# Running slot sums of a graph MoE moved into PSUM, and sums made by tensor_reduce

### What is the reference?

```python
h = x @ W_in + b_in
for l in range(3):
    agg = segment_sum(h[src], dst) / deg
    logits = concat([h, agg]) @ router_W[l] + router_b[l]
    vals, idx = top_k(logits, 2)
    gate_dense = zeros_like(logits).at[rows, idx].set(softmax(vals))
    weak = relu(einsum('nh,ehf->nef', agg, weak_W[l]) + weak_b[l])
    sh = relu(einsum('nh,ehf->nef', agg, strong_W1[l]) + strong_b1[l])
    strong = einsum('nef,efh->neh', sh, strong_W2[l]) + strong_b2[l]
    moe = einsum('ne,neh->nh', gate_dense, concat([weak, strong], axis=1))
    h = h + sigmoid(h @ conf_W[l] + conf_b[l]) * moe
out = h @ W_out + b_out
```

### What was edited?

The running sum of a group moves from SBUF to two PSUM banks (`ps_run`): each unit is added with one operand in the SBUF ring and the other, and the output, in PSUM. The first unit is masked by four `tensor_scalar` operations rather than one broadcast product; the mask is worked out once for all groups. The four sums are folded by one `tensor_reduce` in place of two additions and the self-edge's own term is added into the first of them ahead of it; the four weak results are folded by one `tensor_reduce` too. To free the banks, the weak experts have one bank in place of two, and transposes and logits one in place of two (the second half of `agg` goes through a bank of the first strong product). TensorE and ScalarE therefore take the weak experts in halves, laid between the halves of the second strong product, and the last weak result of a team is added in the following step.

```diff
-        ps_weak = [bank("ps_weak_a"), bank("ps_weak_b")]
+        ps_run = ctx.enter_context(nc.psum_tensor("ps_run", [P, SLOTS * H], F32))
+        ps_weak = [bank("ps_weak"), ps_run[:, 2 * H:4 * H]]
...
-                nc.vector.tensor_scalar(from_cur[:], before_cut[:, bass.ds(g, 1), :].rearrange("p a s -> p (a s)"), -1.0, 1.0, ALU.mult, ALU.add)
                 dve.drain()
                 dve.wait_ge(arrived, first + (r + 2))
-                nc.vector.tensor_tensor(wide_s, rows(first), from_cur[:].unsqueeze(2).to_broadcast([P, SLOTS, H]), ALU.mult).then_inc(ring_free, 1)
+                for b in range(SLOTS):
+                    taken = nc.vector.tensor_scalar(sums[:, b, :], slot(first, b), chosen(from_slot, g, b), None, ALU.mult)
+                taken.then_inc(ring_free, 1)
                 with dve.Fori(first + 1, last) as u:
                     dve.drain()
                     dve.wait_ge(arrived, u + (r + 2))
-                    nc.vector.tensor_tensor(wide_s, wide_s, rows(u), ALU.add).then_inc(ring_free, 1)
+                    nc.vector.tensor_tensor(ps_run[:], rows(u), ps_run[:], ALU.add).then_inc(ring_free, 1)
                 dve.drain()
                 dve.wait_ge(arrived, last + (r + 2))
                 for b in range(SLOTS):
-                    nc.vector.scalar_tensor_tensor(wide_s[:, b, :], ring[:, bass.ds((last % UNITS) * SLOTS + b, 1), :].rearrange("p s n -> p (s n)"), before_cut[:, bass.ds(g + 1, 1), b:b + 1].rearrange("p a s -> p (a s)"), wide_s[:, b, :], ALU.mult, ALU.add)
-                dve.drain()
-                nc.vector.tensor_tensor(wide[:, 0:2 * H], wide[:, 0:2 * H], wide[:, 2 * H:4 * H], ALU.add)
-                dve.drain()
-                nc.vector.scalar_tensor_tensor(part[:], h_res[:, bass.ds(g, 1), :].rearrange("p a n -> p (a n)"), self_on[:, bass.ds(g, 1)], wide[:, 0:H], ALU.mult, ALU.add)
-                dve.drain()
-                nc.vector.tensor_tensor(part[:], part[:], wide[:, H:2 * H], ALU.add)
+                    nc.vector.scalar_tensor_tensor(sums[:, b, :], slot(last, b), chosen(before_cut, g + 1, b), sums[:, b, :], ALU.mult, ALU.add)
+                dve.drain()
+                nc.vector.scalar_tensor_tensor(sums[:, 0, :], h_res[:, bass.ds(g, 1), :].rearrange("p a n -> p (a n)"), self_on[:, bass.ds(g, 1)], sums[:, 0, :], ALU.mult, ALU.add)
+                dve.drain()
+                nc.vector.tensor_reduce(part[:], ps_run[:].rearrange("p (s n) -> p n s", n=H), AX.X, ALU.add)
...
             def add_weak(r, q, j, size):
-                nc.vector.tensor_tensor(experts[:, 0:2 * H], experts[:, 0:2 * H], experts[:, 2 * H:4 * H], ALU.add)
-                dve.drain()
-                nc.vector.tensor_tensor(part[:], experts[:, 0:H], experts[:, H:2 * H], ALU.add).then_inc(weak_added, 1 if size == TEAM else TEAM)
+                nc.vector.tensor_reduce(part[:], weak[j % 2][:].rearrange("p e n -> p n e"), AX.X, ALU.add).then_inc(weak_added, 1 if size == TEAM else TEAM)
...
                     if tail:
                         add_strong(r, q - 1, NS - 1, TEAM)
+                        dve.drain()
+                        add_weak(r, q - 1, TEAM - 1, TEAM)
+                        dve.drain().then_inc(h_done, 1)
...
-            def weak_experts(r, q, size, j):
+            def weak_experts(r, q, size, j, x):
                 n = q + r * BATCHES
-                for x in range(2):
-                    w(pe, weak_copied, n * 8 + (2 * j + x - 1 if size == TEAM else 0))
-                    mm(ps_weak[x][:], even_rows[:], wk_parts[:, r, x * 512:(x + 1) * 512], start=True, stop=False)
-                    for k in range(2):
-                        last = mm(ps_weak[x][:], agg_team_t[:, k, j * P:(j + 1) * P], wk_w[:, k, x * 512:(x + 1) * 512], start=False, stop=k == 1)
+                w(pe, weak_copied, n * 8 + (2 * j + x if size == TEAM else TEAM * x))
+                mm(ps_weak[0][:], even_rows[:], wk_parts[:, r, x * 512:(x + 1) * 512], start=True, stop=False)
+                for k in range(2):
+                    last = mm(ps_weak[0][:], agg_team_t[:, k, j * P:(j + 1) * P], wk_w[:, k, x * 512:(x + 1) * 512], start=False, stop=k == 1)
...
                     if tail:
-                        second(r, q - 1, TEAM, NS - 1)
+                        second(r, q - 1, TEAM, NS - 1, (0,))
+                        weak_experts(r, q - 1, TEAM, 3, 1)
+                        second(r, q - 1, TEAM, NS - 1, (1,))
                     turn_agg(r, q, size)
                     router(r, q, size)
                     strong_first(r, q, size, 0)
                     turn_logits(r, q, size)
-                    weak_experts(r, q, size, 0)
...
+                    weak_experts(r, q, size, 0, 0)
+                    strong_first(r, q, size, 1)
+                    second(r, q, size, 0)
+                    weak_experts(r, q, size, 0, 1)
...
+                    strong_first(r, q, size, 2)
+                    if size > 1:
+                        weak_experts(r, q, size, 1, 0)
+                    second(r, q, size, 1)
+                    if size > 1:
+                        weak_experts(r, q, size, 1, 1)
...
```

More of the change, by code:

```diff
@@ L252, in gnn_kernel @@
         ps_tr = bank("ps_tr")
-        ps_sum = bank("ps_sum")
+        ps_sum = ps_run[:, 0:2 * H]
         ps_mo = [ps_gate, ps_moe]
@@ L765, in rows, with slot, chosen @@
                 def rows(u):
-                    return ring[:, bass.ds((u % UNITS) * SLOTS, SLOTS), :]
+                    return ring[:, bass.ds((u % UNITS) * SLOTS, SLOTS), :].rearrange("p s n -> p (s n)")
+                def slot(u, b):
+                    return ring[:, bass.ds((u % UNITS) * SLOTS + b, 1), :].rearrange("p s n -> p (s n)")
+                def chosen(table, at, b):
+                    return table[:, bass.ds(at, 1), b:b + 1].rearrange("p a s -> p (a s)")
                 first, last = all_of * r + c0, all_of * r + c1
-                wide_s = wide.rearrange("p (s n) -> p s n", n=H)
-                nc.vector.tensor_scalar(from_cur[:], before_cut[:, bass.ds(g, 1), :].rearrange("p a s -> p (a s)"), -1.0, 1.0, ALU.mult, ALU.add)
+                sums = ps_run[:].rearrange("p (s n) -> p s n", n=H)
                 dve.drain()
                 dve.wait_ge(arrived, first + (r + 2))
-                nc.vector.tensor_tensor(wide_s, rows(first), from_cur[:].unsqueeze(2).to_broadcast([P, SLOTS, H]), ALU.mult).then_inc(ring_free, 1)
+                for b in range(SLOTS):
+                    taken = nc.vector.tensor_scalar(sums[:, b, :], slot(first, b), chosen(from_slot, g, b), None, ALU.mult)
+                taken.then_inc(ring_free, 1)
                 with dve.Fori(first + 1, last) as u:
@@ L780, in aggregate @@
                 for b in range(SLOTS):
-                    nc.vector.scalar_tensor_tensor(wide_s[:, b, :], ring[:, bass.ds((last % UNITS) * SLOTS + b, 1), :].rearrange("p s n -> p (s n)"),
-                                                   before_cut[:, bass.ds(g + 1, 1), b:b + 1].rearrange("p a s -> p (a s)"), wide_s[:, b, :],
-                                                   ALU.mult, ALU.add)
+                    nc.vector.scalar_tensor_tensor(sums[:, b, :], slot(last, b), chosen(before_cut, g + 1, b), sums[:, b, :], ALU.mult, ALU.add)
                 dve.drain()
-                nc.vector.tensor_tensor(wide[:, 0:2 * H], wide[:, 0:2 * H], wide[:, 2 * H:4 * H], ALU.add)
+                nc.vector.scalar_tensor_tensor(sums[:, 0, :], h_res[:, bass.ds(g, 1), :].rearrange("p a n -> p (a n)"), self_on[:, bass.ds(g, 1)],
+                                               sums[:, 0, :], ALU.mult, ALU.add)
                 dve.drain()
-                nc.vector.scalar_tensor_tensor(part[:], h_res[:, bass.ds(g, 1), :].rearrange("p a n -> p (a n)"), self_on[:, bass.ds(g, 1)],
-                                               wide[:, 0:H], ALU.mult, ALU.add)
-                dve.drain()
-                nc.vector.tensor_tensor(part[:], part[:], wide[:, H:2 * H], ALU.add)
+                nc.vector.tensor_reduce(part[:], ps_run[:].rearrange("p (s n) -> p n s", n=H), AX.X, ALU.add)
                 dve.drain()
@@ L895, in normalize @@
                                             ALU.subtract, ALU.mult).then_inc(x1_ready, 1)
+            dve.wait_ge(s_long, 1)
+            nc.vector.tensor_scalar(from_slot, before_cut[:], -1.0, 1.0, ALU.mult, ALU.add)
             dve.wait_ge(s_hperm, 16 * GROUPS)
@@ L924, in step @@
                         between()
-                        if s < size:
+                        if s < size - 1:
                             dve.drain()
@@ L1154, in take_t @@
                 into = h_team_t if half < 2 else agg_team_t
-                nc.scalar.activation(into[:, half % 2, 0:size * P], ps_team[half % 2][:, 0:size * P], ACT.Copy).then_inc(tr_copied, 1)
+                turned = ps_w1[0] if half == 3 else ps_tr
```

(167 more changed lines are left out.)

22 lines of the change are left out of this document (8 added, 14 removed).

### What did one profiled run look like?

The page is one execution under the profiler, slowest core; times in us unless marked ns, Lnnn a source line. Parts: engine busy times, 40 slices in busy tenths (PEclk is TensorE's granted clock), DMA queues, the critical chain, the costliest instruction groups (busy, mean ns, idle before and its releaser), DMA issues. The chain is left out here.

```text
span 7642.8 us, 64409 instructions
## 1 busy us (share of the span) xinstructions
PE 3486.8 (46%) x12430; PEld 2030.6 (27%) x12430; DVE 3762.0 (49%) x7774; ACT 1251.3 (16%) x2983; POOL 4631.0 (61%) x4485
## 2 busy tenths in 40 slices
PE   5404787877487787855788787500000000000000
PEld 2302354444244444433444444400000000000000
DVE  8513454443244444523444444255666646666664
ACT  1101222222122222221222222200000000000000
POOL 4256666766466666646766666366656665656655
PEclk9757898998788898977898988755555555555555
DMA  1023222222322222222322222022222211212211
GB/s 41 17 85 86 79 83 80 84 79 85 91 77 81 85 80 76 83 89 81 89 75 79 75 77 69 26 46 45 45 45 45 45 49 42 45 44 45 46 43 40
DMA packets 245993, 491.59 MB, mean 64 GB/s; under 512 B 113431, under 2 KB 129998, under 8 KB 245790
## 3 DMA queue, kind: packets, MB, share of 16 engines
q0 software_dynamic: 182864, 460.49, 22.6%
q1 hardware_dynamic: 63060, 30.30, 1.5%
HBM read 459.42 MB, written 31.05 MB: 64 GB/s over the span
## 5 line engine op out<-in xcount | busy, mean ns | idle before, releaser
L513 POOL DMA_INDIRECT ring<-hidden_tab,stage x2400 | 2595.5, 1081 | 1383.2 <-issue 620.6
L513 POOL DMA_INDIRECT ring<-gat_tab,stage x1600 | 1511.5, 945 | 1001.1 <-DVE strong L1005 535.9
L1467 PE MATMUL ps_w1a<-agg_team_t,wbuf 128*128 128x512 f32 (+1 forms) x1248 | 629.5, 629 | 346.3 <-ACT strong L1181 232.7
L777 DVE TENSOR_TENSOR x_res<-x_res,ring 128x1024 f32<-128x1024 f32 x450 | 551.6, 1226 | 471.1 <-issue 406.6
L1011 DVE TENSOR_REDUCE gacc<-strong 128x132 f32<-128x1188 f32 x296 | 666.4, 2251 | 7.3
L1467 PE MATMUL ps_w1b<-agg_team_t,wbuf 128*128 128x512 f32 (+1 forms) x1248 | 598.1, 602 | 95.7 <-ACT strong L1181 59.2
L1490 PE MATMUL ps_moe<-wbuf,strong 128*128 128x256 f32 x2304 | 557.6, 386 | 73.2 <-issue 73.2
L1490 PE MATMUL ps_gate<-wbuf,strong 128*128 128x256 f32 x2400 | 568.6, 382 | 26.9 <-issue 26.9
L1490 PEld LDWEIGHTS ps_gate<-wbuf,strong 128*128 128x128 f32 x2400 | 435.3, 191 | 132.2 <-issue 68.5
L1490 PEld LDWEIGHTS ps_moe<-wbuf,strong 128*128 128x128 f32 x2304 | 422.3, 193 | 161.6 <-issue 84.1
L1467 PEld LDWEIGHTS ps_w1a<-agg_team_t,wbuf 128*128 128x128 f32 x1248 | 244.8, 207 | 679.8 <-issue 419.1
(11 more groups left out here) (313 smaller groups left out, 4982.6 us busy)
## 6 DMA issues: line engine op xcount, KB each, us to landing
ring<-hidden_tab,stage POOLq DMA_INDIRECT x2400
ring<-gat_tab,stage POOLq DMA_INDIRECT x1600
hidden_tab<-h_res SPq DMA_DIRECT2D x49, 128.0 KB, 1.7
wbuf<-in_L_gnn_strong_W SPq DMA_DIRECT2D x6, 1024.0 KB, 8.7
wbuf<-in_L_gnn_strong_W SPq DMA_DIRECT2D x12, 512.0 KB, 10.6
stage<-slot_tab SPq DMA_DIRECT2D x250, 8.0 KB
wbuf<-in_L_gnn_weak_W SPq DMA_DIRECT2D x6, 512.0 KB, 6.7
slot_tab<-wbuf SPq DMA_DIRECT2D x1, 1584.0 KB, 5.9
```

The costliest lines, as they stand in the source:

```text
L513: return pool.indirect_dma_start(out=ring[:, b, 0:width], out_offset=None, in_=table, in_offset=bass.IndirectOffsetOnAxis(ap=stage[:, b * ...
L777: nc.vector.tensor_tensor(wide_s, wide_s, rows(u), ALU.add).then_inc(ring_free, 1)
L1467: last = mm(ps_w1[c % 2][:, 0:size * P], w1_w[:, k, s, c * P:(c + 1) * P], agg_team_t[:, k, 0:size * P], start=k == 0, stop=k == 1)
```

### What were the times without the change?

| | |
|---|---|
| time, median of 3 runs | 7684.3 us (7656.27 to 7685.33) |
| profiled execution | 7644.37 us, span 7642.8 us |
| granted TensorE clock, mean | 0.721 of full speed |
| TensorE matmul busy | 3486.8 us (46%) |
| VectorE busy | 3762.0 us (49%) |
| ScalarE busy | 1251.3 us (16%) |
| GpSimd busy | 4631.0 us (61%) |

### What happened to the run time?

Slower: a run takes 11.3% more time than it did.

The changed kernel takes 8544.3 us (median of 10 runs, 8515.4 to 8585.4) against 7683.4 us before in the same comparison: a ratio of 1.1128, 95% interval 1.1099 to 1.1156. It is 861 us slower; 7490 us was predicted.

What follows compares the result with a forecast made beforehand. GpSimd, taken as busiest in the MoE layers, and VectorE were held to pace each other through the ring. 7684 - 190 (gathers) + 30 (reductions), and some 30 us less for TensorE's waits: about 7490 us, range 7340 to 7640.

Steps and rivals of the forecast that it cites:

- what the change does to the gathers: MoE layers: a PSUM operand for nearly all large VectorE operations ends most of the 327 us stretch, 270 us off GpSimd.
- that faster gathers reach the end as a gain: MoE layers: of 270 us off GpSimd, perhaps two thirds, 180 to 200 us, shorten the kernel.
- VectorE's waits for the experts: MoE layers: these waits stay, so only perhaps two thirds of GpSimd's 270 us reach the end.
- the busiest engine of the MoE layers: GpSimd, which waited 507 us of 3700 for VectorE to begin a group and was otherwise gathering.
- The 30 us that TensorE was to wait less: MoE layers: an earlier agg spares TensorE some 30 us of its 196 us wait for a finished agg.
- the reason of the rival: One weak and one transpose bank plus slower reductions let the experts' chain set the pace, about 7780 us; slower 0.09.
- The reductions: VectorE, MoE layers: 1.94 us each against 0.69 + 0.43, twice per group: 240 us more, 20 to 40 on the path.

### Why was the prediction wrong?

**The main cause.** The change let GpSimd's indirect gathers follow each other at their full pace, one per 1.25 us, and in such bursts the other engines fall behind: TensorE's signals that a result is ready come late (245 starts of ScalarE hung on one, by 7.6 us on average), and VectorE and TensorE begin some instructions late with no wait ahead of them. Before, additions with two SBUF operands on VectorE held the gathers up (1081 ns each, against 959 after) and so kept the bursts slower. Two runs, one execution each, show it: with only the sum of a group (mask, additions, folding) put back into SBUF the changed kernel took 7765 us instead of 8544; with the sum left in PSUM and GpSimd made to pause before every 8th gather it took 7596 us, on another chip.

**Right: what the change does to the gathers.** It was foreseen that gathers are stretched beside VectorE operations with two SBUF operands, that a PSUM operand ends this, and that some 270 us come off GpSimd. They fell from 2595.5 to 2300.8 us, by 295. The Trainium skill states the contention, without a size (GPSIMD Engine Reference, Specifications): GpSimd shares its SBUF interfaces with VectorE and contends with VectorE instructions that have two SBUF inputs. By that, the trace agrees: 1081 against 959 ns.

**Wrong: that faster gathers reach the end as a gain.** The step that failed took two thirds of those microseconds, 180 to 200 us, to the end of the kernel, with all other engines running as before. They didn't: ScalarE's PSUM reads that began over 2 us after their inputs were there and the engine was free add up to 1285 us before and 2063 us after, 778 us more in a kernel that became 861 us longer. The prediction held that VectorE's waits for the experts stay as they were: its wait for the weak results grew from 453 to 754 us, so it began groups late, and GpSimd waited for it, 1478 us where it had waited 507. The prediction also took GpSimd to be the busiest engine of the MoE layers. By busy time TensorE was, with 3060 us against 2600; some 540 us more of GpSimd's time lay in the short gaps between gathers, so neither stood clearly ahead. The 30 us that TensorE was to wait less didn't come either: its waits for ScalarE at one bank alone grew from 191 to 448 us.

**Wrong: the reason of the rival.** The strongest way to the other side was put at 7780 us: one bank in place of two for the weak experts and for transposes, and slower reductions, would make the experts' chain set the pace. The symptom came, the experts' chain set the pace, but that reason is small: bank sharing, new order and weak reduction together, with the sum of a group in SBUF, took 7765 us against 7668 us for the kernel before on the same chip, 97 us, in one run. What the prediction had no rival for was a cost of the gathers to other engines. The trace of before had it: 1285 us of late starts, most of them in bursts of gathers, on rows that name no cause ("issue") or an unknown releaser ("remote"). The prediction read GpSimd's and VectorE's waits and passed these by.

**The reductions.** A reduction of 1024 elements was put at 1.94 us, for the weak results and the running sum alike, and both together at 240 us more on VectorE. The weak results, in SBUF, took 1.92; the running sum, in PSUM, took 1.23. The two reductions of the changed kernel, by line and form, 2000 to 2800 us:

```profile
L820 DVE TENSOR_REDUCE part<-weak 128x256 f32<-128x1024 f32 x20 | 38.4, 1918 | 143.2 <-ACT weak L1207 112.1 <-issue 30.9
...
L793 DVE TENSOR_REDUCE part<-ps_run 128x256 f32<-128x1024 f32 x20 | 24.5, 1225 | 4.8 <-issue 3.6
```

The two groups of additions had taken 164 us each over the kernel before; the reductions took 282 and 180, so 133 us more where 240 were expected. The masking of the first unit, to which the prediction gave nothing, added 43 us: 249 us for its four operations, against 180 and 26 for the product and its mask before. Neither decided: VectorE was busy some 160 us more in the MoE layers, which took 890 us longer, and it was idle in most of that.

**TensorE's clock** added to it: with more waiting, the mean granted clock of the MoE layers, between its levels of 1.2 and 2.4 GHz, fell from 0.87 to 0.81 of full speed, and the same matmuls were busy for 3256 us instead of 3060.

**What it is not.** Not the amount of data: with gathers of half rows, which leave out half of every sum, the changed kernel took 8571 us. Not the PSUM sums as such: with a memset and a drain ahead of each gather, at 3.6 us a gather, all sums stay in PSUM and late starts fall to 292 us (the time, 12261 us, is then GpSimd's own). The Trainium skill tells that a taken branch outside the resident instructions makes an engine wait for a fetch by DMA (Runtime: NRT & Kernel Launch, Instruction fetch mechanics). The trace doesn't bear that out as the cause here, as from 1000 to 2100 us, where such late stretches lie, no packet of an instruction queue was moved; all DMA queues of that stretch in the changed kernel:

```profile
## 3 DMA queue, kind: packets, MB, share of 16 engines
q0 software_dynamic: 25066, 68.46, 21.6%
q1 hardware_dynamic: 4608, 0.26, 0.3%
```

**Open.** Which shared resource the gathers fill isn't settled. It isn't a backlog of data: counted from the DMA packets, what had been issued and not yet moved was about one gather, two at most, in late stretches as in others. The lateness builds up within a burst, from 6% of ScalarE's PSUM reads in its first 5 us to 67% from 15 to 20 us, and is nearly gone behind it (11 of 315 in the 5 us after), which speaks for the break itself as what makes a pause work; no run held the mean pace and moved the breaks. Whether the recording of the trace takes part in the lateness was not tested. Nor is it shown that the changed kernel with pauses beats the kernel before: it took 7596 us in one run, against 7882 us in one run of the kernel before on that chip and 7683 us in the main comparison.

### What carries over to other kernels?

An engine that a change sets free runs at a pace that the other engines have not met before; if it issues DMAs, look in the trace of before for what they do while it is undisturbed. Stretches in which several engines wait for nothing that the profile shows, or for an unknown releaser, in the same microseconds, can be a cost with one cause, and count among the rivals. Gathers that need not be early can be broken up by a pause: here a pause ahead of every eighth gather was worth some 950 us to the changed kernel.

### What was not expected of the hardware?

- In bursts of indirect gathers of 128 rows, issued back to back at 1.25 us, TensorE's signals to ScalarE came 7.6 us late on average in 245 cases, and VectorE lost 2.3 us between operations of a series without waits; at half the bytes late starts are as many, and with a pause of 2.9 us after every eight they nearly go away (2063 to 362 us).
- The lateness grows with the time that gathers have run without a pause: 19 of 301 PSUM reads late in the first 5 us, 35 of 52 from 15 to 20 us.
- A drain on GpSimd between gathers costs over 2 us: 3.6 us a gather instead of 1.25, with a memset of 0.14 us.
- A strided reduction of 1024 f32 takes 1.92 us from SBUF and 1.23 us from PSUM.
